# Cross attention and FFN on eight cores: each tile of x loaded as two halves of 512 columns

## The edit

Each x tile is loaded by two transfers of 128x512 instead of one of 128x1024, each with a semaphore of its own. Both halves of a tile are issued one after the other, where the one load was. The first statistics call waits for the first half, the second call for the second half.

```diff
-    x_loaded = [sem(f"x_loaded{b}") for b in range(NB)]
+    x_loaded = [[sem(f"x_loaded{b}_{h}") for h in range(2)] for b in range(NB)]
...
                 if what == "x":
-                    sp.dma_start(x_s[i][:, :], x[i * P:(i + 1) * P, :]).then_inc(x_loaded[i], 16)
+                    for h in range(2):
+                        cols = slice(h * HALF, (h + 1) * HALF)
+                        sp.dma_start(x_s[i][:, cols], x[i * P:(i + 1) * P, cols]).then_inc(x_loaded[i][h], 16)
...
             def x_stats(b):
-                dve.wait_ge(x_loaded[b], 16)
                 for h in range(2):
+                    dve.wait_ge(x_loaded[b][h], 16)
                     ln_stats(b, x_s[b], h)
                 ln_aggregate(b)
```

## The program it belongs to

```python
def _layernorm(x, axis=-1, eps=1e-05):
    m = jnp.mean(x, axis=axis, keepdims=True)
    v = jnp.var(x, axis=axis, keepdims=True)
    return (x - m) / jnp.sqrt(v + eps)

# x, ctx_4096: (16, 128, 1024) float32
# _L0_xattn_ref: Q = query @ Wq + bq, K = key @ Wk + bk, V = value @ Wv + bv,
#   32 query heads, 8 key heads, head dimension 32, softmax(Q K^T / sqrt(32)) V, then @ Wo + bo
# _L0_ffn_ref: the last 205 columns of its input times -4, then @ kernel (1024 x 1024), times scale
x = x + _L0_xattn_ref(_layernorm(x, axis=-1), ctx_4096, ctx_4096, ...)
x = x + _L0_ffn_ref(_layernorm(x, axis=-1), L0_ffn_kernel, L0_ffn_scale)
```

## Where the time went without the edit

| what | before |
|---|---|
| time, median of 2 runs | 107.15 us (106.57 to 107.73) |
| time of the profiled execution | 106.51 us |
| its span, slowest core | 104.7 us (8 cores: 103.4 to 104.7) |
| PE busy | 98.9 us, 95% of the span |
| DVE, ACT, POOL busy | 67.0, 44.0, 34.2 us |
| HBM read | 14.29 MB |
| chain that ended last | PE 81%, DMA 11%, SyncE's issues 3% |
| load of an x tile | x2, 512 KB each, median 8.0 us from issue to landing |

### Its profile

One profiled execution on the slowest core, in us unless ns is written; L12 is line 12 of the kernel. 1 busy time (PEld: TensorE's weight loads), 2 busy tenths in 40 slices (PEclk: granted clock), 3 DMA queues, 4 the chain that ended last, 5 costly groups with the idle time before them and its releaser, 6 DMA issues.

```text
span 104.7 us, 1870 instructions; the slowest of 8 cores (103.4 to 104.7 us)
## 1 busy us (share of the span) xinstructions
PE 98.9 (95%) x751; PEld 78.4 (75%) x751; DVE 67.0 (64%) x111; ACT 44.0 (42%) x57; POOL 34.2 (33%) x30
## 2 busy tenths in 40 slices
PE   4979997999999999999999999999999999999990
PEld 4968996999998989598589648765878885464570
DVE  1066889589734640869797979877755689445221
ACT  4304827678844139656961980080108021040000
POOL 4002170700008900996199549960000200200000
PEclk9999999998888889999999999999999999999999
DMA  2999999999999998160140000005990000003222
GB/s 43 252 267 306 317 273 360 319 345 349 357 322 346 274 199 297 45 191 19 28 172 9 0 0 0 0 0 133 405 270 0 0 0 0 0 0 106 101 100 100
DMA packets 5800, 16.51 MB, mean 158 GB/s; under 512 B 544, under 2 KB 928, under 8 KB 5792
## 3 DMA queue, kind: packets, MB, share of 16 engines
q1 hardware_dynamic: 4752, 14.29, 43.5%
q0 software_dynamic: 1040, 2.10, 6.8%
HBM read 14.29 MB, written 1.05 MB: 147 GB/s over the span
## 4 chain that ended last, share of the span: by engine, by line
PE 81%; DMA 11%; SPq 3%; DVE 1%; ACT 1%; issue 0%
PE bank_a L642 13%; PE s_all L740 12%; PE bank_b L642 12%; PE bank_a L709 11%; PE bank_b L709 11%; DMA raw<-kvx 11%; PE bank_y L690 6%; PE s_all L660 4%; PE s_all L601 3%; PE s_all L613 3%; PE bank_d L693 2%; SPq L288 2%; PE s_all L676 2%; DVE kvx_s L264 1%; SPq L275 1%; PE bank_a L740 1%
## 5 line engine op out<-in xcount | busy, mean ns | idle before, releaser
L264 POOL TENSOR_TENSOR wo_s<-raw,wo_s 128x1024 fp32r<-128x1024 f32 x5 | 11.9, 2391 | 17.1 <-ACT wo_s L344 17.1
L466 DVE TRANSPOSE_TENSOR_REDUCE block_max<-s_all 128x32 f32<-128x1024 f32 x8 | 9.5, 1228 | 8.5 <-PE s_all L660 8.5
L642 PEld LDWEIGHTS bank_a<-xt,wq_s 128*128 128x128 f32 x96 | 12.6, 205 | 1.8 <-issue 1.8
L642 PE MATMUL bank_a<-xt,wq_s 128*128 128x256 f32 x96 | 13.8, 299 | 0.0
L740 PE MATMUL s_all<-ffn_s,xnt 128*128 128x512 f16 (+1 forms) x64 | 13.3, 366 | 0.0
L642 PE MATMUL bank_b<-xt,wq_s 128*128 128x256 f32 x96 | 13.2, 296 | 0.0
L642 PEld LDWEIGHTS bank_b<-xt,wq_s 128*128 128x128 f32 x96 | 12.7, 205 | 0.0
L709 PE MATMUL bank_a<-wo_s,y_s 128*128 128x512 f32 x48 | 12.5, 400 | 0.0
L709 PE MATMUL bank_b<-wo_s,y_s 128*128 128x512 f32 x48 | 12.1, 396 | 0.0
L264 POOL TENSOR_TENSOR wq_s<-raw,wq_s 128x1024 fp32r<-128x1024 f32 x4 | 9.5, 2384 | 5.4 <-ACT wq_s L344 5.3
L740 PEld LDWEIGHTS s_all<-ffn_s,xnt 128*128 128x128 f16 x64 | 6.2, 98 | 6.6 <-issue 0.3
(11 more groups left out here) (83 smaller groups left out, 141.9 us busy)
## 6 DMA issues: line engine op xcount, KB each, us to landing
raw<-wq SPq DMA_DIRECT2D x8, 512.0 KB, 8.7
raw<-wo SPq DMA_DIRECT2D x8, 512.0 KB, 8.1
raw<-kvx SPq DMA_DIRECT2D x8, 384.0 KB, 10.1
ffn_s<-ffn_w POOLq DMA_DIRECT2D x1, 2048.0 KB, 9.9
x_s<-x SPq DMA_DIRECT2D x2, 512.0 KB, 8.0
out<-x_s SPq DMA_DIRECT2D x3, 256.0 KB, 2.1
bo_s<-bo SPq DMA_DIRECT2D x1, 512.0 KB, 10.9
out<-x_s SPq DMA_DIRECT2D x1, 192.0 KB, 1.9
```

The lines of the kernel that those rows point to most:

```text
L264: engine.tensor_tensor(raw_part(i, LO), raw_whole(i), raw_part(i, HI).bitcast(F32), ALU.subtract).then_inc(done, 1)
L466: dve.tensor_reduce(block_max[:, 2 * h:2 * h + 2, HI, :], s_all[:, 2 * h:2 * h + 2, :].rearrange("p u (c s) -> p u c s", s=HD), AX, ALU.ma ...
L642: last = pe.matmul(q_bank[m % 2][:, 0:TOK], wq_s[m % WQN][:, w_part, k, :], xt[:, k, x_part, :], start=k == 0 and (w_part, x_part) == TERM ...
```

## Timing with the edit

The edit hardly moved the run time (+0.43%).

The changed kernel takes 107.18 us (median of 43 runs, 106.62 to 108.21). The kernel before, measured beside it, takes 106.66 us (median of 42 runs, 106.33 to 107.73). The ratio is 1.0043 with a 95% interval of 1.0029 to 1.0057: slower by 0.46 us (106.66 x 0.0043, 0.31 to 0.61), which is small but clear of the noise (the two medians alone differ by 0.52 us). The figure of 107.15 us that stood ahead of the prediction came from two runs and was 0.49 us above the later median.

A forecast was written before the change was run, and what follows sets the result against it. The prediction took loads to bound the kernel up to 17 us and TensorE after that. It summed 0 saved and about 0.1 us added on 107.15 us to 107.2 us, range 106.4 to 108.1 us.

The forecast's parts named there:

- The end moves only by as much as TensorE's restart at 17 us moves: Loads bind up to 17 us, then TensorE runs from 17 to 24 us without a gap, so only its restart counts.
- The earlier statistics bring about 0: At the first x tile, at most about 0.65 us saved, taken back at 17 us waiting for the fifth chunk.
- The later issue of the fifth chunk hardly changes its landing: Two issues ahead of it, up to 0.53 us each, hardly matter because it spends 11.16 us in a full queue.
- The loads themselves cost about 0.1 us: In the sequence of loads, 256 more, half-length x packets delay the fifth chunk's landing by 0 to 0.4 us; about 0.1 summed.
- stay within 2%: Whole kernel: time within 2% of the kernel before, chance 0.94.
- The rival: Short packets and late issues at full price delay fifth chunk and Q weights by 2.5 us: 109.7 us; chance 0.04.

## Afterwards

### Why the prediction was right in the time and small in the cost

**The end moves only by as much as TensorE's restart at 17 us moves, when the fifth kvx chunk is there: right.** On the slowest core of each profile that restart moved from 16.97 to 17.20 us, and the first product of Q, the work behind the kvx chunks, from 23.69 to 23.93. (Other cores wait for loads at other places, one up to 20.8 us.) On a second chip, where the kernel before took 105.3 us, every core took 79.4 to 79.7 us from that product to the end, with the change and without it.

**The earlier statistics bring about 0: right.** The prediction said that up to 0.65 us is won ahead of the first x tile's transposes and taken back in the waits for the kvx chunks. In the profile of the changed kernel the 0.29 us of waiting at the transposes are gone, and the longest wait for the split of a chunk is 1.2 us, where it was 0.8 (on the slowest core of each). With one wait for the whole tile in the changed kernel the time was 1.0062 of the time before, with the finer wait 1.0050 on the same chip, and the intervals overlap widely: a gain of about 0.1% isn't excluded.

**The later issue of the fifth chunk hardly changes its landing: right as far as it was tried.** The prediction put it at a microsecond. In the mean of the cores the chunk is issued 1.32 us later, and its split starts 0.18 us later (on the slowest core of each profile 0.72 and 0.23 us). A kernel with whole x tiles in which SyncE only waits 0.6 us behind the first took 0.9976 of the time before (0.9948 to 1.0004). One with two small additional transfers, which issues the fifth chunk 0.84 us later, took 0.9979 (0.9957 to 1.0001).

**The loads themselves cost about 0.1 us: this step failed, in its size and in its reason.** The prediction allowed 0 to 0.4 us for 256 more packets of half the length, with no row behind it, and put 0.1 us into the sum. The change cost 0.46 us. Short packets are not the reason: in one transfer for each tile they took 1.0011 of the time before (0.9993 to 1.0028).

**The main cause** of the 0.46 us is the way x is now fetched: as two column halves in two transfers, each of which reads every second 2 KB of x in HBM. With VectorE waiting for the whole tile again, and these transfers kept, the cost stayed (1.0062, 1.0040 to 1.0084). A later issue, two small transfers more, and short packets in one transfer were each tried apart, and none had a cost that can be told from zero. So it lies in the two transfers by column halves.

What they do to the stream shows best on one core of the second chip. From 4 to 8 us it moved 142 and 119 GB/s in the two windows of 2 us, where the kernel before moved 222 and 265. The second half of the first x tile landed at 8.99 us, where the whole tile had landed at 7.08, and the first product of Q started 1.21 us later (24.69 against 23.48 us). Averaged over all runs there the fastest core lost 0.06 us, the mean core 0.25 and the slowest 0.49 (103.68 to 104.17 us), and the time is that of the slowest. The profile on the first chip has no such stretch (232 against 235 GB/s from 4 to 8 us), though its first product of Q is 0.24 us late in the mean of the cores.

That the gaps in HBM make most of the cost is likely, and not shown. With the same transfers from halves that lie in HBM without gaps the time was 1.0017 of the time before (0.9997 to 1.0038) in place of 1.0050 (1.0021 to 1.0079), and the two intervals overlap. The mean rate from 6 to 8 us was 269 GB/s, against 219 in the changed kernel and 279 before. But in that one execution the first product of Q was still 0.36 us late (0.44 in the changed kernel). Why the stream slows on some cores and not on others stays open.

**The predicted time.** 107.2 us met the 107.18 us measured, but partly by the base: the 107.15 us it started from came from two runs and stood 0.49 us above the median of 42. From 106.66 us the same sum would have given 106.8 us, so that the forecast met the measured time almost exactly was luck. That the time would stay within 2% was right. The rival, slower by over 2% because issues and packets cost full price, did not happen: late issues and short packets, tried apart, cost nothing that can be told from zero.

### What to carry to other kernels

A finer wait pays only if its consumer is what the next engine waits for last; here that was the whole stream of loads, and a faster start of the statistics was given back within 7 us. Cutting a load to get an earlier semaphore changes how memory is read, and that can cost more than the wait was worth. Of the ways to divide x tried here, column halves with gaps in HBM cost 0.5%, the same halves laid out without gaps 0.2% or nothing, and halves by rows, which have no gaps either, 2%. So pieces without gaps are not enough: measure the transfer's own rate for each way. With eight cores, look at the distribution of the spans and not only at one profile: a quarter of the changed kernel's cores had a span over 103.6 us (7% before), and 11 of its 12 runs had at least one such core.

### What was not expected of the hardware

- A tile of 128 rows by 4 KB, cut by rows into two transfers of 64, made the kernel slower by 2.0% (1.0204), and four transfers of 32 rows cost the same (1.0207). From 10 to 12 us the stream moved 220 GB/s on the slowest core with busy transfer engines, against 304 GB/s (means of the cores: 259 and 326).
- The first six issues by SyncE took 0.38 to 0.43 us each in the changed kernel. The two behind them took 3.96 us together on the core with the held-up stream, and 1.20 us on the fastest.
- VectorE's subtraction of 128x768 took 0.95 us alone, and 2.59 us where GpSimd's started 0.09 us ahead of it.
